# Relational graph layers: the gather's DMA adds node rows onto the edge rows, instead of a VectorE sum

## The edit

In the relational layers the gather's destination is `ring_xe` in place of `ring_g`, with an add as its compute operation, so the DMA adds the fetched rows onto the edge rows that lie there. GpSimd waits, ahead of each half, for the edge rows of its eight slots. VectorE's sum and its event are gone; ScalarE's relu waits for the gather itself. The other stages gather as before.

```diff
@@ gpsimd, half(h, i, par)
                     else:
                         pool.wait_ge(ev(ph + ".step_done"), at(ph + ".step_done", H8 * h + H8))
+                    if ph in RELS:
+                        for k in range(H8):
+                            pool.wait_ge(xe_in[par * H8 + k], edge_rows_seen(ph, i + 1, par))
                     pool.sem_inc(ev("pool_turns"), 1)
                     for k in range(H8):
                         s = par * H8 + k
+                        if ph in RELS:
+                            nc.gpsimd.indirect_dma_start(
+                                out=ring_xe[:, s, :], out_offset=None, in_=table,
+                                in_offset=bass.IndirectOffsetOnAxis(ap=idx[:, par, k:k + 1], axis=0),
+                                compute_op=ALU.add).then_inc(gath[s], 16)
+                            continue
@@ scalar, relational layers
-                def relus(h, par):
+                def relus(h, i, par):
                     for k in range(H8):
                         s = par * H8 + k
-                        act.wait_ge(ev(ph + ".msg_sum"), at(ph + ".msg_sum", H8 * h + k + 1))
+                        act.wait_ge(gath[s], gathers_seen(ph, i + 1, par))
                         act.activation(ring_xe[:, s, :], ring_xe[:, s, :], ACT.Relu).then_inc(ev(ph + ".msg_made"), 1)
@@ vector, produce(h, i, par, k)
                         .then_inc(ev(ph + ".hot_made"), 1)
-                    dve.wait_ge(gath[s], gathers_seen(ph, i + 1, par))
-                    dve.wait_ge(xe_in[s], edge_rows_seen(ph, i + 1, par))
-                    v.tensor_tensor(ring_xe[:, s, :], ring_g[:, s, :], ring_xe[:, s, :], ALU.add).then_inc(ev(ph + ".msg_sum"), 1)
```

More of the change, by code:

```diff
@@ L192, in total @@
                 return hv if stage in ATTS else 8 * (hv > 0) + hv * (H8 if stage in RELS else H4)
-            if event in ("msg_sum", "msg_made"):
+            if event == "msg_made":
                 return hv * H8 * (stage in RELS)
@@ L460, in _ @@
                     prep(2 * i + 1, i, 1)
-                    relus(2 * i, 0)
+                    relus(2 * i, i, 0)
                     prep(2 * i + 2, i + 1, 0)
-                    relus(2 * i + 1, 1)
-                relus(HALVES_B - 1, 0)
+                    relus(2 * i + 1, i, 1)
+                relus(HALVES_B - 1, HALVES_B // 2, 0)
                 act.wait_ge(ev(ph + ".added"), at(ph + ".added", 8 + SB))
```

## The computation

```python
for l in range(2):
    m = relu(h[src] + xe)                       # 53125 x 128
    seg = etype * n + dst                       # 8 relations x 3125 nodes
    sums = segment_sum(m, seg, 8 * n)
    mean = sums / maximum(cnt, 1)[:, None]
    h = einsum('rnd,rdo->no', mean.reshape(8, n, 128), w[l]) + h @ root[l] + b[l]
    h = batch_norm(h, gamma[l], beta[l])        # relu after the first
```

## Baseline

| | before |
|---|---|
| time, median of 3 | 4512.31 us (4507.69 to 4514.95) |
| span of the profiled execution | 4502.6 us |
| TensorE matmul busy | 3067.1 us (68%) |
| VectorE busy | 2921.8 us (65%) |
| GpSimd busy | 2834.8 us (63%) |
| ScalarE busy | 982.5 us (22%) |
| largest link of the chain that ended last | GpSimd's gathers, L403, 32% of the span |
| software DMA queue (the gathers) | 250.80 MB, 20.6% of 16 engines' span |

### Profiler output for the unedited kernel

How to read it: one execution, slowest core, us unless ns; L and a number is a source line. 1 busy time by engine, 2 the same in 40 slices (tenths; PEclk the granted TensorE clock), 3 DMA queues, 4 the chain that set the end, 5 groups by cost and what they waited for, 6 DMA issues and landing times.

```text
span 4502.6 us, 73107 instructions
## 1 busy us (share of the span) xinstructions
PE 3067.1 (68%) x12255; PEld 2075.0 (46%) x12256; DVE 2921.8 (65%) x8899; ACT 982.5 (22%) x3628; POOL 2834.8 (63%) x2906
## 2 busy tenths in 40 slices
PE   5888866777785577777636666537667765766675
PEld 5777753333335233333524444316555553555553
DVE  5222237777778677777862222268888886888787
ACT  0000002222223222222310000014444442222222
POOL 3777776777771577777017777716666652666664
PEclk7555556666659666666855555568988887888888
DMA  2221114333340333333112112113333322333332
GB/s 68 52 52 52 52 40 112 104 105 104 105 92 0 100 105 104 104 104 104 6 28 52 52 52 53 49 52 88 90 89 91 90 76 72 89 88 89 87 89 75
DMA packets 288760, 339.79 MB, mean 75 GB/s; under 512 B 63778, under 2 KB 226780, under 8 KB 288732
## 3 DMA queue, kind: packets, MB, share of 16 engines
q0 software_dynamic: 107520, 250.80, 20.6%
q1 hardware_dynamic: 181212, 88.70, 6.9%
HBM read 324.53 MB, written 14.71 MB: 75 GB/s over the span
## 4 chain that ended last, share of the span: by engine, by line
POOL 32%; issue 22%; PE 15%; DVE 13%; DMA 11%; ACT 4%; DVEq 2%; POOLq 1%; ACTq 0%; SPq 0%
POOL rings L403 32%; DMA rings<-h_table,idx 7%; PE bank L636 5%; DMA rings<-kv_table,idx 3%; PE bank L735 3%; ACT arena L530 2%; DVE Y L994 1%; PE bank L677 1%; PE bank L651 1%; DVE arena L1153 1%; PE bank L579 1%; DVE arena L903 1%; PE bank L705 1%; DVE rings L1116 1%; PE bank L698 1%
## 5 line engine op out<-in xcount | busy, mean ns | idle before, releaser
L403 POOL DMA_INDIRECT rings<-h_table,idx x1968 | 1865.3, 948 | 903.6 <-issue 802.4
L403 POOL DMA_INDIRECT rings<-kv_table,idx x928 | 930.6, 1003 | 614.6 <-issue 348.2
L636 PE MATMUL bank<-rings 128*128 128x256 f32 x2080 | 1022.6, 613 | 361.5 <-ACT rings L456 202.4
L903 DVE TENSOR_TENSOR arena<-bank,arena 128x256 f32 (+2 forms) x1504 | 577.2, 384 | 986.5 <-PE bank L579 437.3
L579 PE MATMUL bank<-rings 128*128 128x128 f32 x1856 | 722.8, 494 | 319.7 <-DMA rings<-h_table,idx 267.0
L636 PEld LDWEIGHTS bank<-rings 128*128 128x128 f32 x2080 | 469.2, 274 | 913.9 <-DVE arena L903 702.6
L579 PEld LDWEIGHTS bank<-rings 128*128 128x128 f32 x1856 | 468.0, 313 | 517.4 <-DMA rings<-h_table,idx 376.3
L456 ACT ACTIVATE rings<-rings 128x128 f32<-128x128 f32 x1040 | 321.1, 309 | 823.4 <-DVE rings L976 816.1
L976 DVE TENSOR_TENSOR rings<-rings 128x128 f32<-128x128 f32 x1040 | 306.4, 295 | 216.7 <-DMA rings<-h_table,idx 206.3
L705 PE MATMUL bank<-arena,rings 128*128 x1888 | 308.0, 313 | 151.6 <-ACT rings L517 151.6
L735 PE MATMUL bank<-arena,rings 128*128 128x137 f32 (+1 forms) x1856 | 318.6, 339 | 115.5 <-DVE arena L1153 63.4
(11 more groups left out here) (186 smaller groups left out, 2919.0 us busy)
## 6 DMA issues: line engine op xcount, KB each, us to landing
rings<-in_edge_attr SPq DMA_DIRECT2D x1040, 64.0 KB, 1.9
rings<-h_table,idx POOLq DMA_INDIRECT x1968
rings<-kv_table,idx POOLq DMA_INDIRECT x928
kv_table<-arena SPq DMA_DIRECT2D x2, 3200.0 KB, 11.1
h_table<-H SPq DMA_DIRECT2D x3, 1600.0 KB, 7.3
h_table<-arena SPq DMA_DIRECT2D x1, 1600.0 KB, 7.1
out<-X SPq DMA_DIRECT2D x1, 1536.0 KB, 6.9
wrel<-in_L_gnn_weight SPq DMA_DIRECT2D x2, 512.0 KB, 5.5
```

The source lines that it names most:

```text
L403: nc.gpsimd.indirect_dma_start(out=ring[:, s, :], out_offset=None, in_=table, in_offset=bass.IndirectOffsetOnAxis(ap=idx[:, par, k:k + 1], ...
L636: nc.tensor.matmul(bank[k][:, 0:SEG], ring_xe[:, s, :], ring_oh2[:, s, :], start=True, stop=True)\
L903: v.tensor_tensor(a, bank[(per * par + k) % 8][:, 0:width], a, ALU.add).then_inc(ev(ph + ".added"), 1)
```

## Forecast, written ahead of the run

The prediction took GpSimd's gather instructions to bound the relational layers. It summed 4512 + 26 (waits) + 99 (longer gathers) = 4637 us, range 4500 to 4890.

## Timing with the edit

The edit cost 13.5% of the run time.

The changed kernel takes 5115.64 us (median of 4, 5108.06 to 5118.66), the kernel before 4510.0 us beside it: 605.6 us more, a ratio of 1.1347, 95% interval 1.1311 to 1.1382.

What follows compares the result with a forecast made beforehand.

Steps and rivals of the forecast that it cites:

- GpSimd sets the pace, and VectorE's sum is off the path: Relational layers: GpSimd's gathers take 1.25 us a step; removing VectorE's sum, 0.295 us a step, buys almost nothing.
- The longer gather instruction: GpSimd's relational gathers: describing a transfer that also reads its destination adds 0.095 us to each of 1040, 99 us.
- the cost follows the rows described: GpSimd's gather instruction: length follows rows, not bytes, since twice-width rows take 1003 ns against 948.
- a third party beside read and write: GpSimd's gather instruction: also reading the destination could cost up to half the instruction, 0.47 us.
- a tenth of the instruction: GpSimd's gather instruction: the value taken for the add's extra cost, 0.095 us each, with much doubt.
- Eight more waits in each half of eight steps: GpSimd, ahead of each half's first gather: partly hidden waits cost 0.2 us in each of 130 halves, 26 us.
- The edge rows must land before the gather, and this chain closes early: Relational layers: the new chain adds about 1.9 us, yet closes some 4 us early if adding gathers land within about 5.
- Only a sum gone from each layer's ends: Layer starts and ends: strongest opposite case, gathers cost no more and waits hide, 4508 us; faster given 0.10.

## Looking back

### Why the prediction was wrong

**Main cause of the outcome.** In the relational layers the kernel runs at the pace of GpSimd's gather instructions, and the add made each of the 1040 longer: 1542 ns against 945 for the plain gathers of the same width elsewhere in the same run. From each layer's first gather to its last, the kernel before took 652.76 and 650.39 us, the changed one 958.35 and 958.04: 613.2 us more, where the whole kernel lost 605.6. With the add put alone on the kernel before, VectorE's sum kept, it took 5119.3 us; with the add alone taken off the changed kernel, 4514.77 us.

**GpSimd sets the pace, and VectorE's sum is off the path: right.** The steps of the layers (one tile of 128 edges each) took 1.25 us before and 1.845 us after, both times the instruction and a gap of 0.30 us, and 282 us less work on VectorE gave back almost nothing.

**The longer gather instruction, put at 0.095 us each, 99 us in all: this is the step that failed.** The mechanism was named and its sign was right, its size was off by a factor of six: 0.596 us each by the medians (1540 against 944 ns), some 617 us in all. The forecast of 4637 us, with 4890 as its upper end, rests on that one term. Two thoughts behind it fell. One was that the cost follows the rows described, with half the instruction, 0.47 us, as the most a third party beside read and write could add. With gathers of 64 rows the add still costs 509 ns, and with 128 it costs 596, above that bound; on a straight line through the two about 422 ns of it are there whatever the rows. What GpSimd does in that fixed time stays open. It is not the moving of the data: adding gathers of half-width rows took 1541 ns. The other was to take a tenth of the instruction as the likeliest value, for which no row spoke. The range did not cover its own bound either: 0.47 us for each of 1040 gathers gives 489 us and, with the 26 us for the waits, 5027 us. The gathers with rows of twice the width, 1003 ns on average against 948, were no evidence on a different kind of instruction; their median is 946 ns, so they did not even show a cost of their own.

**Eight more waits in each half of eight steps, put at 0.2 us, 26 us in all: wrong, it is nothing.** The gap ahead of the first gather of a half is 0.30 us as everywhere else, and a half lasts 14.76 us, eight plain steps. With the add alone on the kernel before, which has none of these waits, the two layers' gathers stretched over 959.4 and 958.4 us, no less than with them. The waits fit into the 1.54 us of the instruction before.

**The edge rows must land before the gather, and this chain closes early: right in the steady state.** The gathers are never held up by them between a layer's first and last: the gap is 0.30 or 0.31 us ahead of all 64 later halves of the second layer. It was overlooked at the start of each layer: the first gather now begins 38.23 us after the memset ahead of it, 35.29 before, and 19.44 against 15.75 in the first layer. That is 6.6 us later in both together.

**Only a sum gone from each layer's ends: too little.** From the last gather's start to what follows it, the first layer went from 101.08 to 95.55 us. In the second, the last gather started at 2148.66 us and ScalarE's first copy of the next part at 2162.61, 13.95 us later; now they stand at 2762.85 and 2769.21, 6.36 us apart. That is 13.1 us back in both together. In the second layer it has two parts. The first is a backlog of VectorE. It works in order, and before the change it stood waiting for each landed gather in the last half before it could add a product into `arena`, so eight of these adds were left over at the end, 0.64 us or more apart. These are the rows of the kernel before:

```profile
2156.34 0.29 DVE L976 TENSOR_TENSOR rings<-rings 128x128 f32<-128x128 f32 x1 [0.72 <-DMA rings<-h_table,idx]
...
2157.33 0.42 DVE L903 TENSOR_TENSOR arena<-bank,arena 128x256 f32 x1 [0.70 <-PE bank L636]
2157.97 0.42 DVE L903 TENSOR_TENSOR arena<-bank,arena 128x256 f32 x1 [0.21 <-DVE arena L903]
...
2162.15 0.42 DVE L903 TENSOR_TENSOR arena<-bank,arena 128x256 f32 x1 [0.21 <-DVE arena L903]
```

After the change one such add follows each product as it comes, and a single one is left when the last product is done:

```profile
2767.00 0.31 ACT L465 ACTIVATE rings<-rings 128x128 f32<-128x128 f32 x1 [1.28 <-DMA rings<-h_table,idx]
2767.16 0.42 DVE L912 TENSOR_TENSOR arena<-bank,arena 128x256 f32 x1 [1.56 <-PE bank L645]
...
2768.75 0.42 DVE L912 TENSOR_TENSOR arena<-bank,arena 128x256 f32 x1 [1.17 <-PE bank L645]
```

From the start of the last operation on landed rows to ScalarE's copy took 2162.61 - 2156.34 = 6.27 us before and takes 2769.21 - 2767.00 = 2.21 now, 4.1 us back. The second part, 3.5 us, comes from the slower pace of the gathers: that last operation started 7.68 us after the start of the last gather before, and starts 4.15 us after it now, as the data of the last gather lands less far behind. The runs tell the two apart. With the add taken off the changed kernel they were 2.21 and 7.00 us, and with the add alone on the kernel before, VectorE's sum kept, 6.28 and 4.18 us.

**The sum as measured:** 613.2 us of longer gathers, 6.6 us of later starts, 13.1 us back at the ends: 606.7 us, against 605.6 between the medians and 608.5 between the two profiled executions.

**Where the add is paid, and what the row of a gather covers.** The add is paid in GpSimd's own instruction, 1540 ns against 944, and halving the bytes leaves it at 1541. The Trainium skill, page "DMA: Bandwidth & Descriptors", section "SWDGE vs HWDGE vs iDMA", says that an accumulate during a DMA has to come from GpSimd, where software computes the descriptors. The trace agrees as far as it can. It also shows that the row of a gather ends before its data has landed: the second layer's first adding gather ends at 1806.35 us, and the relu that waits for it starts at 1808.12 us. The page "Perfetto Trace Analysis" of the Trainium skill, section "DMA Instruction — SWDGE (GPSIMD)", says that such an instruction's row ends when the last descriptor is written and not when the data has moved. These rows agree.

### What to carry to other kernels

Before work is moved into a DMA, look at which engine writes its descriptors and whether that engine sets the pace: here 0.295 us on an engine with room were traded for 0.596 us on the one without. An adding indirect DMA of 128 rows cost GpSimd 1.54 us against 0.94 for a copying one, and most of the surplus stayed with fewer rows or fewer bytes, so if the gather must add, few large DMAs are the direction to try (not tried here). Price a new kind of instruction by one measurement of it, not by a fraction of an old one.

### What I had not expected of the hardware

- The surplus of an adding indirect DMA on GpSimd is mostly fixed: 596 ns at 128 rows, 509 ns at 64. The adding instruction takes 1339, 1412 and 1540 ns for 32, 64 and 128 rows, and 1541 ns for 128 rows of half the width. Plain gathers take 903 and 944 ns for 64 and 128 rows.
- An adding gather sends a packet for each row: 128 small packets came with each of the 1040 gathers, 64 fewer for 64 fewer rows and 32 fewer for another 32, while the queue sent 107520 in all with plain gathers of either size.
- The same gather instruction is now and then stretched by 0.03 us or more over its median. In 600 us of the second layer this happened to 26 of 479 gathers in the kernel before, to 112 of 475 with the add taken off the changed kernel, to 2 of 325 (over 600 us) in the changed kernel, and to 107 of 320 with adding rows of half the width. Of the 112, 87 have VectorE's add from PSUM into the arena over their last 0.3 us, and of the 107, 96; but so have 302 of the 363 unstretched ones and 151 of the 213. So whether VectorE's work stretches them is not shown, and the cause stays open. With the add off the changed kernel the gathers' stretch of the two layers was 656.6 and 656.1 us against 652.8 and 650.4, 9.6 us more. The later starts add 6.3 us and the shorter ends give 8.2 back, which leaves 7.6 us of the 10.1 us between the medians. The profiled execution of that run was itself a long one, 17.6 us longer than the profiled kernel before, with some 11 us of it behind the relational layers, where nothing was changed.
- TensorE's granted clock fell from 0.66 to 0.50 in the relational stretch, that is to its lower level of 1.2 GHz throughout; TensorE was busy for 501.13 of 650.39 us before and for 628.37 of 957.99 us now. Matmuls ran 711 ns on average against 613, and it cost nothing, as GpSimd's step of 1.845 us was longer than the 1.22 us of a step's two matmuls.
